# Statistics one output tile later, x's squares ahead of k's copies, and the first tile as k, k, v, v

### What does this kernel compute?

```python
def _L0_attn_ref(x, Wqkv, bqkv, Wout, bout):
    qkv = jnp.einsum('btd,de->bte', x, Wqkv) + bqkv
    q, k, v = jnp.split(qkv, 3, axis=-1)
    q = q / jnp.linalg.norm(q, axis=-1, keepdims=True)
    k = k / jnp.linalg.norm(k, axis=-1, keepdims=True)
    kv = jnp.sum(k * v, axis=-2, keepdims=True)
    out = q * kv
    return jnp.einsum('btd,de->bte', out, Wout) + bout

def _L0_ffn_ref(x, w1_w, w1_s, w2_w, w2_s, h1_w, h1_s, h2_w, h2_s, w3_w, w3_s):
    h = jax.nn.silu(_tlin(x, w1_w, w1_s)) * _tlin(x, w2_w, w2_s)   # _tlin: x @ w.T * s
    h = jax.nn.gelu(_tlin(h, h1_w, h1_s), approximate=False)
    h = jax.nn.gelu(_tlin(h, h2_w, h2_s), approximate=False)
    return _tlin(h, w3_w, w3_s)

xn = _layernorm(x, axis=-1)
x = x + _L0_attn_ref(xn, ...) + _L0_ffn_ref(xn, ...)
```

### What was edited?

TensorE: the ones-matmuls of piece p+1 stand after output tiles 2, 4, 6 of k and the first tile of q or v, instead of after 1, 3, 5, 7 of k; the norm's ones-matmuls stand two tiles later. ScalarE: `square_x` stands before `take`, and `rstd` and `inverse_norm` are moved. The first tile's halves are worked k, k, v, v instead of k, v, k, v, with the second half's first four k tiles interleaved over the features as the first half's are. The second half's x load waits for two weight units instead of for x. `kvp` keeps 32 partial sums that are added once at the end, instead of an add after every product. The PSUM banks (`psum_order`) follow the new order; that hunk is left out here.

```diff
--- before.py
+++ after.py
@@ -158,7 +165,7 @@
         cst = en(nc.sbuf_tensor("cst", [128, 168], F32))
         ones_sb = en(nc.sbuf_tensor("ones_sb", [128, 128], BF16))
         kv_acc = en(nc.sbuf_tensor("kv_acc", [128, 8], F32))
-        kvp = en(nc.sbuf_tensor("kvp", [128, 8], F32))
+        kvp = en(nc.sbuf_tensor("kvp", [128, 32], F32))
         blk = en(nc.sbuf_tensor("blk", [128, 11 * 8192], F16))
         ring = en(nc.sbuf_tensor("ring", [128, NR * 2048], F16))
         ta = en(nc.sbuf_tensor("ta", [128, 512], F32))
@@ -393,7 +400,8 @@
             for p in range(2):
                 if p == 1:
                     sp.dma_start(out=cst[:, :], in_=consts).then_inc(s_ini, 16)
-                    sp.wait_ge(s_x[12], 16)
+
+                    sp.wait_ge(s_w[1], 16)
                 t0 = TILES[0] * TT + p * 512
                 for c in range(0, DC, 2):
                     sp.dma_start(out=blk[:, c * 2048:(c + 2) * 2048].bitcast(F32).rearrange("p (c t) -> p c t", c=2)
@@ -511,20 +519,19 @@
                         m = pe.matmul(out, w[:, lo:lo + 128], src, start=(kc == 0), stop=(kc == DC - 1))
                 m.then_inc(s_mm[kind], 1)
-            def first_tiles():
-
+            def first_tiles(p):
                 for oc in range(4):
-                    room(("k", 0, oc))
+                    room(("k", p, oc))
                 w = [landed(pe, ("k", 0, oc // 2)) for oc in range(4)]
                 for kc in range(DC):
-                    if kc in (3, 5, 7):
-                        stat_pair(1, kc // 2 - 1)
-                    pe.wait_ge(s_xn, kc + 1)
+                    if p == 1 and kc >= 4 and kc % 2 == 0:
+                        norm_pair("k", 0, kc // 2)
+                    pe.wait_ge(s_xn, p * DC + kc + 1)
                     for oc in range(4):
                         lo = kc * 256 + oc % 2 * 128
-                        m = pe.matmul(halves(("k", 0, oc))[0], w[oc][:, lo:lo + 128],
-                                      steps(rows(xn_buf[0], kc), 0)[0], start=(kc == 0), stop=(kc == DC - 1))
+                        m = pe.matmul(halves(("k", p, oc))[0], w[oc][:, lo:lo + 128],
+                                      steps(rows(xn_buf[0], kc), p)[0], start=(kc == 0), stop=(kc == DC - 1))
                         if kc == DC - 1:
                             m.then_inc(s_mm["k"], 1)
@@ -624,30 +631,49 @@
             pe.wait_ge(s_one, 16)
             for j in range(4):
                 stat_pair(0, j)
-            first_tiles()
+            first_tiles(0)
+            stat_pair(1, 0)
+            out_tile("k", 0, 4)
+            stat_pair(1, 1)
+            stat_pair(1, 2)
+            out_tile("k", 0, 5)
             stat_pair(1, 3)
+            out_tile("k", 0, 6)
+            out_tile("k", 0, 7)
+            norm_pair("k", 0, 0)
+            norm_pair("k", 0, 1)
+            first_tiles(1)
             for oc in range(4, DC):
-                out_tile("k", 0, oc)
-            for oc in range(DC):
-                out_tile("v", 0, oc)
-                if oc >= 4:
-                    norm_pair("k", 0, oc - 4)
-            for p in range(1, 5):
+                out_tile("k", 1, oc)
+                if oc % 2 == 0:
+                    stat_pair(2, oc // 2 - 2)
+            for p in range(2):
+                for oc in range(DC):
+                    out_tile("v", p, oc)
+                    if p == 0 and oc in (1, 3):
+                        stat_pair(2, oc // 2 + 2)
+                    if p == 0 and oc >= 4:
+                        norm_pair("k", 1, oc - 4)
+            for p in range(2, 5):
                 for oc in range(DC):
                     out_tile("k", p, oc)
-                    if p < 4 and oc % 2:
-                        stat_pair(p + 1, oc // 2)
+                    if p < 4 and oc in (2, 4, 6):
+                        stat_pair(p + 1, oc // 2 - 1)
                 normed = "k"
                 if p in QP:
                     for oc in range(DC):
                         out_tile("q", p, oc)
-                        if oc < 4:
-                            norm_pair("k", p, oc)
+                        if p < 4 and oc == 0:
+                            stat_pair(p + 1, 3)
+                        if 2 <= oc < 6:
+                            norm_pair("k", p, oc - 2)
                     normed = "q"
                 for oc in range(DC):
                     out_tile("v", p, oc)
-                    if oc < 4:
-                        norm_pair(normed, p, oc)
+                    if p not in QP and oc == 0:
+                        stat_pair(p + 1, 3)
+                    if 2 <= oc < 6:
+                        norm_pair(normed, p, oc - 2)
             for t in range(2):
                 hidden1(t)
                 for g in range(NG):
@@ -696,7 +722,7 @@
                                             "q": (rq_b, s_qln, s_rq, p - 2)}[kind]
                 dst = seg(dst, p)
                 if kind == "k" and p > 1:
-                    ac.wait_ge(s_kv, PIECES[p][0] * DC)
+                    ac.wait_ge(s_tm, PIECES[p][0] * DC)
                 if kind == "q" and p > 3:
                     ac.wait_ge(s_qs, DC)
                 ac.wait_ge(s_nrm, NORMS.index((kind, p)) * 4 + 4)
@@ -758,33 +784,46 @@
             for c in range(DC):
                 square_x(0, c)
             rstd(0)
-            for c in range(DC):
+            for c in range(4):
                 square_x(1, c)
             ac.wait_ge(s_ini, 16)
             for oc in range(DC):
-                if oc == 3:
+                if oc == 6:
                     rstd(1)
                 take("k", 0, oc)
+                if oc < 2:
+                    square_x(1, 2 * oc + 4)
+                    square_x(1, 2 * oc + 5)
+            inverse_norm("k", 0)
+            for oc in range(DC):
+                square_x(2, oc)
+                take("k", 1, oc)
             for oc in range(DC):
                 take("v", 0, oc)
-            inverse_norm("k", 0)
-            for p in range(1, 5):
+                if oc == 4:
+                    rstd(2)
+            inverse_norm("k", 1)
+            for oc in range(DC):
+                take("v", 1, oc)
+            for p in range(2, 5):
                 for oc in range(DC):
-                    take("k", p, oc)
                     if p < 4:
                         square_x(p + 1, oc)
-                if p < 4:
-                    rstd(p + 1)
+                    take("k", p, oc)
                 normed = "k"
                 if p in QP:
+                    if p < 4:
+                        rstd(p + 1)
                     for oc in range(DC):
                         take("q", p, oc)
-                        if oc == 4:
+                        if oc == 6:
                             inverse_norm("k", p)
                     normed = "q"
                 for oc in range(DC):
                     take("v", p, oc)
-                    if oc == 4:
+                    if p not in QP and oc == 0:
+                        rstd(p + 1)
+                    if oc == 6:
                         inverse_norm(normed, p)
             for t in range(2):
                 gate(t)
@@ -846,9 +885,7 @@
                 ve.tensor_mul(prod, rows(kbuf, oc), rows(vbuf, oc)).then_inc(s_tp, 1)
                 ve.wait_ge(s_tp, j + 1)
                 ve.scalar_tensor_tensor(prod, prod, 1.0, rstdn_b, ALU.mult, ALU.mult,
-                                        accum_out=kvp[:, oc:oc + 1]).then_inc(s_tm, 1)
-                ve.wait_ge(s_tm, j + 1)
-                ve.tensor_add(kv_acc[:, oc:oc + 1], kv_acc[:, oc:oc + 1], kvp[:, oc:oc + 1]).then_inc(s_kv, 1)
+                                        accum_out=kvp[:, j:j + 1]).then_inc(s_tm, 1)
             def scale_by_norm(s):
                 ve.wait_ge(s_rq, s + 1)
@@ -856,7 +893,11 @@
                     ve.tensor_mul(rows(qbuf[s], oc), rows(qbuf[s], oc), rq_b).then_inc(s_qs, 1)
             def scale_by_kv():
-                ve.wait_ge(s_kv, 4 * DC)
+                ve.wait_ge(s_tm, 4 * DC)
+                ve.tensor_add(kvp[:, 0:16], kvp[:, 0:16], kvp[:, 16:32]).then_inc(s_kv, 1)
+                ve.wait_ge(s_kv, 1)
+                ve.tensor_add(kv_acc[:, :], kvp[:, 0:8], kvp[:, 8:16]).then_inc(s_kv, 1)
+                ve.wait_ge(s_kv, 2)
                 ve.wait_ge(s_qs, 2 * DC)
                 for s in range(2):
                     for oc in range(DC):
@@ -1016,28 +1057,34 @@
                     rest_22(G)
                     rest_21_12(G)
-            ve.memset(kv_acc[:, :], 0.0).then_inc(s_set, 1)
-            ve.wait_ge(s_set, 1)
             for j in range(4):
                 stat_pair(0, j)
             rstd(0)
             for c in range(DC):
                 normalise(0, c)
-                if c % 2:
-                    stat_pair(1, c // 2)
+            for j in range(4):
+                stat_pair(1, j)
+            norm_pair("k", 0, 0)
+            norm_pair("k", 0, 1)
             rstd(1)
             for c in range(DC):
```

(84 more changed lines are left out.)

### What did one profiled run look like?

How to read it: one execution, slowest core, us unless ns; L and a number is a source line. 1 busy time by engine, 2 the same in 40 slices (tenths; PEclk the granted TensorE clock), 3 DMA queues, 4 the chain that set the end, 5 groups by cost and what they waited for, 6 DMA issues and landing times.

```text
span 2668.3 us, 31226 instructions; the slowest of 8 cores (2659.1 to 2668.3 us)
## 1 busy us (share of the span) xinstructions
PE 2575.0 (97%) x11760; PEld 1154.6 (43%) x11760; DVE 1077.2 (40%) x1180; ACT 503.6 (19%) x618; POOL 211.5 (8%) x404
## 2 busy tenths in 40 slices
PE   6677999999999999999999999999999999999999
PEld 2233444444444444444444444444444444444444
DVE  5565524442333333533334622333333353333364
ACT  4445552111111111111111011111111111111110
POOL 0000000000000000000000000000000000000000
PEclk9888999999999999999999999999999999999999
DMA  9533545488454445444545974434555455544574
GB/s 213 117 78 76 102 72 98 75 173 174 88 95 85 81 88 94 86 81 87 95 87 106 195 125 79 71 57 82 91 87 91 83 87 88 92 82 87 87 139 114
DMA packets 77777, 266.39 MB, mean 100 GB/s; under 512 B 8640, under 2 KB 8768, under 8 KB 77376
## 3 DMA queue, kind: packets, MB, share of 16 engines
q0 software_dynamic: 57600, 209.74, 46.5%
q1 hardware_dynamic: 20032, 54.65, 6.8%
HBM read 455.20 MB, written 18.87 MB: 178 GB/s over the span
## 4 chain that ended last, share of the span: by engine, by line
PE 93%; DVE 3%; ACT 2%; issue 1%; DMA 1%; DVEq 0%; SPq 0%; ACTq 0%
PE ps L580 65%; PE ps L545 17%; PE ps L511 10%; PE ps L563 2%; DMA blk<-x_fm 1%; ACT blk L682 1%; DVE blk L880 1%; ACT blk L663 1%; DVE blk L833 1%; DVE blk L835 0%; PE ps L499 0%; DVE blk L804 0%; PE ps L488 0%; DVE tb L953 0%; DVE blk L891 0%
## 5 line engine op out<-in xcount | busy, mean ns | idle before, releaser
L580 PE MATMUL ps<-blk,ring 128*128 128x512 f16 x8064 | 1745.2, 379 | 10.9 <-DVE blk L918 2.5
L580 PEld LDWEIGHTS ps<-blk,ring 128*128 128x128 f16 x8064 | 789.3, 98 | 966.8 <-issue 19.4
L545 PE MATMUL ps<-blk,ring 128*128 128x512 f16 x2048 | 443.5, 379 | 2.0 <-DVE blk L918 1.0
L511 PE MATMUL ps<-blk,ring 128*128 128x512 f16 x1248 | 298.1, 399 | 10.4 <-DVE blk L835 6.3
L545 PEld LDWEIGHTS ps<-blk,ring 128*128 128x128 f16 x2048 | 200.2, 98 | 244.1 <-issue 2.9
L378 POOL DMA_DIRECT2D ring<-h_t x256 | 135.1, 528 | 1462.0 <-PE ps L580 1242.2
L996 DVE TENSOR_TENSOR tb<-ps,ta 128x512 f32<-128x512 f32 x72 | 49.8, 691 | 413.1 <-PE ps L580 413.1
L511 PEld LDWEIGHTS ps<-blk,ring 128*128 128x128 f16 x1248 | 126.6, 102 | 175.8 <-issue 42.6
L1005 DVE TENSOR_TENSOR ring<-ring 128x2048 f16<-128x2048 f16 x72 | 88.2, 1225 | 182.9 <-PE ps L580 182.9
L732 ACT ACTIVATE blk<-ps,cst 128x512 f16<-128x512 f32 x64 | 44.0, 687 | 549.6 <-PE ps L580 549.6
L953 DVE TENSOR_TENSOR tb<-ps,tb 128x512 f32<-128x512 f32 x72 | 49.8, 692 | 190.0 <-PE ps L580 190.0
(11 more groups left out here) (61 smaller groups left out, 886.4 us busy)
## 6 DMA issues: line engine op xcount, KB each, us to landing
ring<-h_t POOLq DMA_DIRECT2D x256, 512.0 KB, 5.2
ring<-w_t POOLq DMA_DIRECT2D x96, 512.0 KB, 5.3
blk<-x_fm SPq DMA_DIRECT2D x48, 512.0 KB, 9.6
ring<-wqkv_t POOLq DMA_DIRECT2D x40, 512.0 KB, 5.3
part_fm<-blk SPq DMA_DIRECT2D x16, 512.0 KB, 8.6
blk<-part_fm SPq DMA_DIRECT2D x32, 256.0 KB, 13.4
out_fm<-blk SPq DMA_DIRECT2D x32, 256.0 KB, 9.4
ring<-wout_t POOLq DMA_DIRECT2D x8, 512.0 KB, 7.8
```

The costliest lines, as they stand in the source:

```text
L511: m = pe.matmul(out, w[:, lo:lo + 128], src, start=(kc == 0), stop=(kc == DC - 1))
L545: m = pe.matmul(p[h], w[:, kc * 256 + jo * 128:kc * 256 + (jo + 1) * 128], rows(xn, kc)[:, h * 512:(h + 1) * 512], start=(kc == 0), stop=( ...
L580: m = pe.matmul(bank(k, G), w[:, kc * 128:(kc + 1) * 128], chunk(OPERAND[layer][k], kc), start=(first and kc == 0), stop=(kc == 15), skip_ ...
```

### How fast was the old version?

| | before |
|---|---|
| time, median of 3 runs | 2666.28 us (2665.88 to 2669.53) |
| the profiled execution | 2669.87 us |
| its span, slowest of 8 cores (core 1) | 2668.3 us |
| spans of the 8 cores | 2659.1 to 2668.3 us |
| TensorE busy | 2575.0 us, 97% of the span |
| VectorE busy | 1077.2 us, 40% |
| ScalarE busy | 503.6 us, 19% |
| granted TensorE clock, mean over the span | 0.990 |

### What happened to the run time?

Change in run time: -1.4%.

| | before | after |
|---|---|---|
| time, median | 2667.9 us (4 runs, 2665.9 to 2669.5) | 2633.3 us (4 runs, 2626.4 to 2916.9) |
| ratio | | 0.9859, 95% interval 0.9832 to 0.9886 |
| the profiled execution | 2669.87 us | 2638.54 us |
| its span, slowest core | 2668.3 us (core 1) | 2637.0 us (core 0) |
| spans of the 8 cores | 2659.1 to 2668.3 us | 2615.3 to 2637.0 us |

The kernel is faster by 1.1 to 1.7%. In the profiled execution after, cores 0 and 1 had a granted clock of 0.985 over the span and the six others 0.994 to 0.997; three executions without such a pair took 2626.4, 2628.0 and 2628.1 us. The 2916.9 us are of an execution in which a whole die had 0.883 to 0.891 and which counts in the median of 2633.3 us, but such executions are left out of the ratios and of the experiments.

The account below looks back on a forecast made before the run. TensorE was taken to bound the whole kernel, though idle at times in the projections. Terms: -38 us of waits, -12 us of clock, +2 us added, together -48 us, giving 2618 us, between 2602 and 2640.

Parts of the forecast that it names:

- the main mechanism: In the projections: with x's square ahead of the eviction and ones-matmuls a tile later, the 4.7 us chain runs beside a tile.
- 38 of 43.2 us of waits before the ones-matmul of the squares are gained: TensorE stands 12 times until VectorE's add is there, 43.2 us in all; 38 us of it counted as gained.
- x's square ahead of the copy and a tile of distance together take the chain off TensorE's path: Evict, square k, square x, add: 4.7 us before TensorE goes on; with both moves this runs beside a tile.
- TensorE bounds a pair of tiles afterwards, with VectorE close behind: Per pair of tiles: TensorE 6.9 us plus 0.86 us of ones-matmuls, VectorE 7.5 us, ScalarE 6.4 us.
- what is added costs 2 us: Second half's k directly after the first's, its x later, and VectorE as the new limit: 2 us added.
- the other side: In-order VectorE waits for ScalarE's squares, holding up products that free k's buffer; later x stretches the start; then about 2672 us.
- 12 us of clock come back: From 40 to 280 us a clock near 0.9 costs about 20 us; fewer holes bring 12 of them back.
- the 6.3 us of waits for normalised x stay: TensorE's waits for normalised x, 6.3 us, were claimed to remain unchanged.
- the large wait: TensorE's wait before the ones-matmul of the squares for VectorE's add, 43.2 us in 12 waits, 38 us to be gained.

### Why was the prediction right?

2618 us (2602 to 2640) was forecast, 2633 us is the median and 2628 us what the undisturbed executions take, after 2668. The direction and the main mechanism were right; the gain was forecast as 48 us and is 40. The main cause: from the second tile on TensorE no longer stands between k tiles for the statistics of the next tile. With the orders of TensorE, ScalarE and VectorE from the second tile on put back together, and nothing else, the kernel took 2659.1 us, 31 of the 40 us; on core 3, whose clock was undisturbed, 28.2 us of waits before the ones-matmul of the squares returned, in 8 waits, where the changed kernel has none. With the first tile's order put back instead it took 2638.7 us, which is most of what is left. The core meant below is core 3 throughout.

- That 38 of 43.2 us of waits before the ones-matmul of the squares are gained was right, and slightly low. They went from 45.0 to 2.0 us.
- That x's square ahead of the copy and a tile of distance together take the chain off TensorE's path was right, and either alone takes most of it off. The waits before that ones-matmul from 105 to 360 us are 28.2 us with both put back (2659.1 us), 6.2 us with the ones-matmuls alone put back (2627.4 us), 7.1 us with the copies ahead of the squares and VectorE's adds at their old places (2628.3 us) and none in the changed kernel. The chain takes 4.7 us and a tile 3.45 us, so one tile of distance leaves about 1.2 us of it, an estimate from these two; the longest wait seen there was 1.1 us. That the two times are no longer than 2628 us does not make one half superfluous: the waits for copies fell meanwhile from 9.5 to 5.3 and 4.7 us, since in the changed kernel another loop limits the stage. With that loop loosened, by VectorE's statistics adds moved behind the product, the kernel took 2618.8 us with the squares ahead, 9.5 us less than with the copies ahead (the norm adds stand elsewhere too in that one).
- That TensorE bounds a pair of tiles afterwards, with VectorE close behind, and that what is added costs 2 us, is where the forecast was too good. The waits for copies rose from 4.3 to 12.2 us, those for weights from 7.5 to 14.5 us and those of the interleaved first tiles for normalised x from 2.3 to 7.1 us, 19.7 us in all. The first has a cause that was named as the other side and given no price in the sum: VectorE, in order, waits for ScalarE's square of x and so holds up the product that frees k's buffer. That loop of ScalarE and VectorE took 9.12 us for a pair of tiles, not 7.8. With VectorE's adds behind that product and nothing else changed the pair took 7.78 us and the kernel 2618.8 us. That VectorE comes close behind was read from its work, 7.5 us in 7.8; what bound was order.
- The waits for weights and at the interleaved tiles have in part to do with x of the second half waiting for two weight units: with that wait put back the two are together 14.5 us instead of 21.6, against 9.8 before the change, and the kernel took 2622.8 us. This core is one of those that start late; on core 7 the two are 14.6 us in the changed kernel. Why the cores differ is open.
- That 12 us of clock come back was about right. The feed-forward stage starts 40.3 us earlier and the waits account for 27.3; the 13.0 left go with a granted clock of 0.97 to 1.00 between 50 and 250 us where it was 0.89 to 0.90.
- That the 6.3 us of waits for normalised x stay was slightly off: they fell to 3.6 us.
- The first tile's new order was given nothing of its own in the sum, but 13.3 us of the waits that went lie in the first tile: the second tile's statistics stood among its narrow k tiles. With this part of the change put back the kernel took 2638.7 us, so it is worth about 11 us, less than it could be by the 5 us that its x wait costs.
- That the 32 partial sums are added once at the end instead of after every product was not tried alone. The two parts above, 31 and 11 us, already make up the 40 us, so little can be left for it.

So that the sum came out within 8 us is partly luck: 5 us more of the large wait were gained than forecast, 18 us more of other waits were added, and the rest went to and fro in smaller amounts.

### What carries over to other kernels?

Where one engine waits at the same place in every period, list the chain between its last work and its next, and compare it with one unit of that engine's work. If it is longer by little, moving the consumer one unit later or taking one step out of the chain removes most of the wait (here 28.2 us became 6.2 or 7.1); whether doing both pays can be seen only when nothing else limits the stage. Then write the order of the helpers down as a loop too, since an in-order engine that waits for one input holds back the buffer that the other engine needs; busy shares don't show this, a chain without any instruction of the bounding engine does. The Trainium skill, in "Perfetto Trace Analysis", section "Optimization Strategy", advises to find the gaps of the engine at issue and what blocks it, and to make those dependencies start sooner; the runs here agree, with the addition that a dependency that starts sooner can hold up another one (9.12 us against 7.78). And where the time is that of the slowest core, look at the start on every core: here one load that waits for another left the earliest core as it was and made the latest 4.6 us later.

### What did the runs show of the hardware?

Where no whole die was low, in 7 of 28 executions of the kernel after and its variants, and in 5 of 13 of the kernel before taken beside the variants, one pair of cores, not always the same, had a lower granted clock while the other cores had theirs. Over the span the pair had 0.984 to 0.986 where the others had 0.993 to 0.997, and 0.981 to 0.983 where they had 0.989 to 0.992 in the kernel before; the time was 10 to 19 us longer in the new kernels and 7 to 12 us in the kernel before (2675.8 to 2680.3 us). The profiled execution after, core 0 and then core 2 (same columns as the earlier trace rows):

```profile
110.00:150.00 40.00, 38.78 (x147) 15.97 (x148) 32.61 (x37) 23.30 (x24) 2.65 (x5) 0.81 0.75 161
```

```profile
100.00:150.00 50.00, 45.84 (x202) 19.59 (x201) 40.05 (x46) 28.72 (x30) 3.71 (x7) 0.97 0.68 145
```

Before that, from 30 to 40 us, core 0's TensorE was busy for 2.20 us only, and its clock fell to 0.50 (40 to 45 us), which is the lower of its two levels; where core 2, after a like fall (0.50 from 50 to 55 us), came back to 1.00 from 60 us on, core 0 came back only to 0.81. It had that from 70 to 180 us, busy for 99% of it, and was back at 1.00 from 190 us on; a matmul of 512 columns had a mean of 436 ns there, and 379 ns at the full clock. It reached the feed-forward stage at 378.0 us, core 2 at 361.4. In the execution with cores 6 and 7 that was profiled (VectorE's adds behind the product) both had 0.81 from 80 to 180 us in the same way; in others it was cores 4 and 5. The Trainium skill, in "TensorE: Matmul & The Clock Gate", section "Seeing it yourself", tells of a third state of 13/16, 81.2% of the clock, for a whole die when three of its cores run dense matmuls. The level is the one seen here, and one execution with the first tile's order put back had 0.813 to 0.815 on a whole die over its span and 0.994 to 0.995 on the other; but in the execution shown two cores of the die had it and two did not, and from 400 to 2600 us, with eight cores at dense matmuls, all had 1.00. What picks the pair was not tried and stays open.
